# A fused attention and feed-forward kernel: the last input tile issued ahead of the first sends, and new orders on all engines

## What was changed

Only the order tables change; the functions they name stay as they are, and so does all arithmetic. On the DMA queue the last x tile (`("load", 23)`) goes ahead of the two sends of the first feed. On the other engines many operations change places, and the products of zeros are put in other places: `idle` 65 before and 69 after, `idle_into` 25 and 23, `idle_free` 3 and 2, in the lines of the diff. A cut of the diff:

```diff
 SP_ORDER
-    ("load", 19), ("load", 20), ("load", 21), ("load", 22), ("send", 0, 0), ("send", 0, 1), ("load", 23),
+    ("load", 19), ("load", 20), ("load", 21), ("load", 22), ("load", 23), ("send", 0, 0), ("send", 0, 1),
     ("send", 1, 0), ("send", 1, 1), ("send", 2, 0), ("send", 2, 1), ("send", 3, 0), ("send", 3, 1), ("send", 4, 0),
...
 DVE_ORDER
-    ("maxima", 4), ("maxima", 5), ("norm1", 6), ("reduce", 22, 0), ("reduce", 22, 1), ("reduce", 23, 0),
-    ("reduce", 23, 1), ("high_part", 1, 4), ("context", 4), ("low_part", 1, 4), ("norm1", 7), ("maxima", 6),
-    ("scale_p", 7), ("context", 5), ("norm2", 4), ("high_part", 1, 5), ("low_part", 1, 5), ("maxima", 7),
-    ("norm2", 5), ("context", 6), ("join_out", 1), ("norm2", 6), ("context", 7), ("high_part", 2, 0),
+    ("join_out", 0), ("reduce", 20, 0), ("reduce", 20, 1), ("reduce", 21, 0), ("reduce", 21, 1), ("maxima", 4),
+    ("maxima", 5), ("reduce", 22, 0), ("reduce", 22, 1), ("norm1", 6), ("reduce", 23, 0), ("reduce", 23, 1),
+    ("high_part", 1, 4), ("high_part", 1, 5), ("context", 4), ("low_part", 1, 4), ("low_part", 1, 5), ("norm1", 7),
+    ("maxima", 6), ("scale_p", 7), ("context", 5), ("norm2", 4), ("norm2", 5), ("maxima", 7), ("context", 6),
+    ("join_out", 1), ("norm2", 6), ("context", 7), ("high_part", 2, 0), ("high_part", 2, 1), ("low_part", 2, 0),
...
 PE_ORDER
-    ("turn_u", 6), ("turn_uhat", 4), ("turn_probs", 7), ("apply_g2", 6), ("turn_uhat", 5), ("idle_free", 1, 2),
-    ("weigh", 7), ("idle_free", 1, 1), ("hidden", 2, 0), ("hidden", 2, 1), ("add_resid", 2), ("add_resid", 3),
+    ("turn_probs", 7), ("turn_uhat", 4), ("turn_uhat", 5), ("apply_g2", 6), ("idle_free", 1, 1), ("weigh", 7),
+    ("hidden", 2, 0), ("hidden", 2, 1), ("idle_free", 1, 1), ("add_resid", 2), ("add_resid", 3), ("turn_u", 7),
...
 ACT_ORDER
-    ("copy_uhat", 7), ("gelu", 3, 5), ("gelu", 4, 0), ("gelu", 4, 1), ("gelu", 4, 2), ("take_low", 3),
-    ("take_out", 3), ("gelu", 4, 3), ("gelu", 4, 4), ("gelu", 4, 5), ("take_low", 4), ("take_out", 4),
+    ("copy_uhat", 7), ("gelu", 3, 5), ("gelu", 4, 0), ("gelu", 4, 1), ("gelu", 4, 2), ("gelu", 4, 3), ("gelu", 4, 4),
+    ("gelu", 4, 5), ("take_out", 3), ("take_low", 3), ("take_low", 4), ("take_out", 4),
...
 POOL_ORDER
-    ("scale_p", 4), ("scale_p", 5), ("p_into_u", 4), ("low_part", 1, 0), ("low_part", 1, 1), ("low_part", 1, 2),
-    ("root1", 6), ("scale_p", 6), ("low_part", 1, 3), ("root1", 7), ("p_into_u", 5), ("p_into_u", 6), ("p_into_u", 7),
+    ("scale_p", 5), ("low_part", 1, 0), ("low_part", 1, 1), ("low_part", 1, 2), ("root1", 6), ("scale_p", 6),
+    ("low_part", 1, 3), ("p_into_u", 4), ("root1", 7), ("p_into_u", 5), ("p_into_u", 6), ("p_into_u", 7),
```

More of the change, by code:

```diff
@@ L136 @@
     ("centre",), ("reduce", 0, 0), ("reduce", 1, 0), ("reduce", 2, 0), ("reduce", 3, 0), ("reduce", 4, 0),
[L137 to L140, removed]
@@ L141 @@
-    ("context", 2), ("context", 3), ("reduce", 15, 0), ("norm2", 2), ("norm2", 3), ("reduce", 16, 0),
-    ("reduce", 17, 0), ("reduce", 18, 0), ("reduce", 18, 1), ("norm1", 4), ("norm1", 5), ("reduce", 19, 0),
-    ("reduce", 19, 1), ("join_out", 0), ("reduce", 20, 0), ("reduce", 20, 1), ("reduce", 21, 0), ("reduce", 21, 1),
-    ("maxima", 4), ("maxima", 5), ("norm1", 6), ("reduce", 22, 0), ("reduce", 22, 1), ("reduce", 23, 0),
-    ("reduce", 23, 1), ("high_part", 1, 4), ("context", 4), ("low_part", 1, 4), ("norm1", 7), ("maxima", 6),
@@ L146 @@
-    ("scale_p", 7), ("context", 5), ("norm2", 4), ("high_part", 1, 5), ("low_part", 1, 5), ("maxima", 7),
-    ("norm2", 5), ("context", 6), ("join_out", 1), ("norm2", 6), ("context", 7), ("high_part", 2, 0),
-    ("high_part", 2, 1), ("low_part", 2, 0), ("low_part", 2, 1), ("high_part", 2, 2), ("low_part", 2, 2),
-    ("high_part", 2, 3), ("low_part", 2, 3), ("high_part", 2, 4), ("norm2", 7), ("low_part", 2, 4),
-    ("high_part", 2, 5), ("low_part", 2, 5), ("scale_u", 7), ("high_part", 3, 0), ("high_part", 3, 1),
@@ L151 @@
[L151 to L155, removed]
+    ("reduce", 5, 0), ("norm1", 0), ("centre_basis",), ("norm1", 1), ("reduce", 6, 0), ("reduce", 7, 0),
@@ new lines @@
+    ("maxima", 0), ("maxima", 1), ("reduce", 8, 0), ("reduce", 9, 0), ("context", 0), ("reduce", 10, 0), ("norm1", 2),
+    ("reduce", 11, 0), ("stack_g2",), ("context", 1), ("stack_f",), ("norm1", 3), ("maxima", 2), ("norm2", 0),
+    ("norm2", 1), ("reduce", 12, 0), ("maxima", 3), ("reduce", 13, 0), ("reduce", 14, 0), ("context", 2),
+    ("context", 3), ("reduce", 15, 0), ("reduce", 16, 0), ("norm2", 2), ("norm2", 3), ("reduce", 17, 0),
+    ("reduce", 18, 0), ("reduce", 18, 1), ("norm1", 4), ("norm1", 5), ("reduce", 19, 0), ("reduce", 19, 1),
@@ new lines @@
+    ("high_part", 2, 2), ("low_part", 2, 1), ("low_part", 2, 2), ("high_part", 2, 3), ("norm2", 7),
+    ("low_part", 2, 3), ("high_part", 2, 4), ("low_part", 2, 4), ("high_part", 2, 5), ("low_part", 2, 5),
+    ("scale_u", 7), ("high_part", 3, 0), ("high_part", 3, 1), ("low_part", 3, 0), ("low_part", 3, 1),
+    ("high_part", 3, 2), ("join_out", 2), ("low_part", 3, 2), ("high_part", 3, 3), ("high_part", 3, 4),
+    ("low_part", 3, 3), ("low_part", 3, 4), ("high_part", 3, 5), ("low_part", 3, 5), ("high_part", 4, 0),
@@ L156 @@
+    ("low_part", 4, 0), ("high_part", 4, 1), ("low_part", 4, 1), ("high_part", 4, 2), ("low_part", 4, 2),
+    ("high_part", 4, 3), ("low_part", 4, 3), ("high_part", 4, 4), ("low_part", 4, 4), ("high_part", 4, 5),
+    ("low_part", 4, 5), ("join_out", 3), ("join_out", 4),
 )
@@ L158 @@
     ("warm", 4), ("turn_cw",), ("coefficients0",), ("idle", 3, 8), ("queries_keys",), ("idle", 3, 8),
[L159 to L182, removed]
@@ L183 @@
-    ("scores", 7), ("apply_g2", 5), ("weigh", 6), ("idle_into", 1, 1), ("project_hi", 1, 5), ("project_lo", 1, 5),
-    ("turn_u", 6), ("turn_uhat", 4), ("turn_probs", 7), ("apply_g2", 6), ("turn_uhat", 5), ("idle_free", 1, 2),
-    ("weigh", 7), ("idle_free", 1, 1), ("hidden", 2, 0), ("hidden", 2, 1), ("add_resid", 2), ("add_resid", 3),
-    ("turn_u", 7), ("hidden", 2, 2), ("turn_uhat", 6), ("hidden", 2, 3), ("project_hi", 2, 0), ("project_hi", 2, 1),
-    ("project_lo", 2, 0), ("project_lo", 2, 1), ("project_hi", 2, 2), ("hidden", 2, 4), ("apply_g2", 7),
@@ L188 @@
[L188 to L197, removed]
+    ("token_matrix",), ("idle", 3, 7), ("lane_matrix",), ("idle", 3, 7), ("sum_rows", 0, 0), ("idle", 3, 2),
@@ new lines @@
+    ("coefficients1", 0), ("idle", 3, 10), ("coefficients1", 1), ("idle", 3, 4), ("sum_rows", 0, 1), ("idle", 3, 6),
+    ("coefficients1", 2), ("bases",), ("idle", 3, 1), ("sum_rows", 1, 0), ("sum_rows", 1, 1), ("idle", 3, 3),
+    ("turn_basis",), ("idle", 7, 1), ("idle", 3, 1), ("idle", 7, 1), ("turn_phat", 0), ("gram_basis",),
+    ("idle", 7, 3), ("turn_phat", 1), ("scores", 0), ("idle", 3, 2), ("idle", 7, 1), ("scores", 1), ("idle", 7, 1),
+    ("idle", 3, 1), ("idle", 7, 1), ("idle", 3, 1), ("turn_probs", 0), ("idle", 3, 2), ("turn_probs", 1),
@@ new lines @@
+    ("weigh", 0), ("fold_f",), ("sum_rows", 2, 0), ("sum_rows", 2, 1), ("weigh", 1), ("idle", 3, 1), ("idle", 7, 3),
+    ("idle", 3, 5), ("sum_rows", 3, 0), ("turn_u", 0), ("sum_rows", 3, 1), ("turn_phat", 2), ("idle", 7, 2),
+    ("turn_u", 1), ("idle", 7, 3), ("scores", 2), ("add_resid", 0), ("apply_g2", 0), ("idle_into", 0, 2),
+    ("apply_g2", 1), ("idle_into", 0, 3), ("turn_phat", 3), ("idle_into", 0, 2), ("turn_probs", 2), ("scores", 3),
+    ("idle_into", 0, 4), ("weigh", 2), ("turn_uhat", 0), ("turn_uhat", 1), ("turn_probs", 3), ("idle_into", 0, 1),
@@ new lines @@
+    ("hidden", 0, 0), ("idle_into", 0, 4), ("weigh", 3), ("hidden", 0, 1), ("sum_rows", 4, 0), ("project_hi", 0, 0),
+    ("hidden", 0, 2), ("turn_u", 2), ("turn_u", 3), ("hidden", 0, 3), ("project_lo", 0, 0), ("project_hi", 0, 1),
+    ("project_lo", 0, 1), ("hidden", 0, 4), ("hidden", 0, 5), ("apply_g2", 2), ("apply_g2", 3), ("project_hi", 0, 4),
+    ("project_hi", 0, 3), ("project_hi", 0, 2), ("project_lo", 0, 2), ("project_lo", 0, 3), ("sum_rows", 4, 1),
+    ("sum_rows", 5, 0), ("sum_rows", 5, 1), ("idle_into", 0, 1), ("project_lo", 0, 4), ("turn_uhat", 2),
@@ new lines @@
+    ("turn_uhat", 3), ("idle_into", 0, 1), ("project_hi", 0, 5), ("project_lo", 0, 5), ("hidden", 1, 0),
+    ("hidden", 1, 1), ("add_resid", 1), ("idle_into", 1, 1), ("hidden", 1, 2), ("project_hi", 1, 0), ("turn_phat", 4),
+    ("idle_into", 1, 1), ("turn_phat", 5), ("project_hi", 1, 1), ("idle_into", 1, 1), ("scores", 4), ("scores", 5),
+    ("sum_rows", 6, 0), ("sum_rows", 6, 1), ("hidden", 1, 3), ("project_hi", 1, 2), ("turn_probs", 4),
+    ("project_lo", 1, 0), ("project_lo", 1, 1), ("project_lo", 1, 2), ("hidden", 1, 4), ("hidden", 1, 5),
@@ new lines @@
+    ("idle_into", 1, 1), ("weigh", 4), ("sum_rows", 7, 0), ("sum_rows", 7, 1), ("turn_phat", 6), ("idle_into", 1, 1),
+    ("project_hi", 1, 4), ("project_hi", 1, 3), ("turn_probs", 5), ("turn_u", 4), ("scores", 6), ("weigh", 5),
```

(53 more changed lines are left out.)

## The program it belongs to

```python
pooled = x.reshape(Bb, Cc, n, K, n, K).sum(axis=(3, 5))
h = jnp.einsum('bcij,ce->bije', pooled, channel_weights).reshape(Bb, n * n, EMBED)   # 64 x 196 x 192
h = h + attention(layernorm(h))       # qkv = h @ W_qkv + b, softmax(q k / sqrt(192)) v
h = h + ffn(layernorm(h))             # gelu(h @ W0 + b0) @ W1 + b1, W0 and W1 mixed from masks
```

## Baseline

| what | before |
|---|---|
| median of 2 runs | 107.61 us (107.46 to 107.77) |
| profiled execution, its own time | 107.82 us |
| its span, slowest core (core 0) | 106.0 us |
| spans of the 8 cores | 104.1 to 106.0 us |
| PE / DVE / ACT / POOL busy | 92% / 74% / 48% / 51% |
| HBM read / written | 21.08 / 1.20 MB |
| granted TensorE clock, core 0 | 0.993 of full speed |

### Profiler output for the unedited kernel

The page is one execution under the profiler, slowest core; times in us unless marked ns, Lnnn a source line. Parts: engine busy times, 40 slices in busy tenths (PEclk is TensorE's granted clock), DMA queues, the critical chain, the costliest instruction groups (busy, mean ns, idle before and its releaser), DMA issues.

```text
span 106.0 us, 2123 instructions; the slowest of 8 cores (104.1 to 106.0 us)
## 1 busy us (share of the span) xinstructions
PE 97.5 (92%) x758; PEld 87.0 (82%) x758; DVE 78.8 (74%) x175; ACT 50.5 (48%) x129; POOL 54.3 (51%) x127
## 2 busy tenths in 40 slices
PE   5999999999999999999999988988899999999920
PEld 3349999998989789999989866976888899999920
DVE  1412657855989989799999997986888388979830
ACT  4001020002246241565975739899655994485620
POOL 7940000004997018999999998975199720300000
PEclk9999999999999999999999999999999999999997
DMA  3889999999999999999999998940000110003111
GB/s 68 190 225 296 289 322 326 303 355 340 264 367 387 317 311 340 323 330 342 348 327 353 345 323 327 242 137 5 0 0 6 67 46 0 0 0 117 40 33 49
DMA packets 5129, 22.42 MB, mean 211 GB/s; under 512 B 623, under 2 KB 1711, under 8 KB 5118
## 3 DMA queue, kind: packets, MB, share of 16 engines
q1 hardware_dynamic: 5092, 22.19, 65.6%
q10 hardware_dynamic: 26, 0.09, 0.5%
HBM read 21.08 MB, written 1.20 MB: 210 GB/s over the span
## 4 chain that ended last, share of the span: by engine, by line
PE 55%; POOL 30%; issue 6%; ACT 4%; ACTq 0%; POOLq 0%
PE ps L618 52%; POOL h_lo L1142 9%; POOL inv_std L1108 4%; POOL inv_std L1132 3%; POOL w_f L1096 2%; POOL phat_split L429 1%; PE ps L783 1%; POOL phat_split L426 1%; POOL phat_tok L418 1%; POOL uhat_split L440 1%; PE ps L766 1%; ACT L1021 1%; POOL phat_split L427 1%; POOL u_split L1123 1%; POOL u_split L1127 1%
## 5 line engine op out<-in xcount | busy, mean ns | idle before, releaser
L532 DVE TENSOR_REDUCE pooled<-xs 128x98 f32<-128x1568 f32 (+1 forms) x30 | 42.8, 1452 | 10.2 <-DMA xs<-x 10.2
L618 PE MATMUL ps<-nothing 128*128 128x120 f32 (+1 forms) x226 | 37.0, 302 | 1.3 <-POOL nothing L1055 1.3
L618 PEld LDWEIGHTS ps<-nothing 128*128 128x128 f32 x226 | 30.0, 195 | 4.4 <-issue 2.7
L618 PE MATMUL ps<-h_hi,w_parts 128*128 128x392 f32 (+1 forms) x90 | 23.0, 325 | 0.0
L618 PE MATMUL ps<-h_lo,w_parts 128*64 128x392 f32 (+3 forms) x60 | 17.5, 316 | 0.0
L1021 ACT ACTIVATE h_f<-ps 128x392 f32<-128x392 f32 (+1 forms) x30 | 12.8, 436 | 7.1 <-PE ps L618 5.3
L618 PEld LDWEIGHTS ps<-h_hi,w_parts 128*128 128x128 f32 x90 | 15.0, 190 | 0.8 <-ACT h_hi L1023 0.2
L1123 POOL TENSOR_TENSOR u_split<-p_tok,zero 98x48 fp32r<-98x48 f32 x8 | 2.2, 272 | 24.4 <-ACT p_tok L962 24.4
L1142 POOL TENSOR_TENSOR h_lo<-h_f,h_hi 128x392 fp32r<-128x392 f32 x10 | 10.1, 1039 | 0.3 <-ACT h_hi L1023 0.3
L618 PEld LDWEIGHTS ps<-h_lo,w_parts 128*64 128x64 f32 (+1 forms) x60 | 9.6, 162 | 0.5 <-POOL h_lo L1142 0.2
L1132 POOL TENSOR_TENSOR inv_std<-var,minus_half 98x2 f32<-98x2 f32 x8 | 6.1, 774 | 5.6 <-DVE var L581 5.1
(11 more groups left out here) (127 smaller groups left out, 151.5 us busy)
## 6 DMA issues: line engine op xcount, KB each, us to landing
xs<-x SPq DMA_DIRECT2D x24, 784.0 KB, 25.8
out<-out_a SPq DMA_DIRECT2D x3, 196.0 KB, 2.1
w0t<-wfc SPq DMA_DIRECT2D x1, 576.0 KB, 21.8
w_f<-wproj SPq DMA_DIRECT2D x1, 576.0 KB, 25.8
wqkv_sb<-wqkv SPq DMA_DIRECT2D x1, 432.0 KB, 4.8
out<-out_b SPq DMA_DIRECT2D x3, 98.0 KB, 3.5
out<-out_a SPq DMA_DIRECT2D x2, 98.0 KB, 1.8
out<-out_b SPq DMA_DIRECT2D x2, 49.0 KB, 2.6
```

Of the source, the lines that this page charges most:

```text
L532: dve.tensor_reduce(pooled[:, g, at], xs[:, g % XBUFS, at], AX.X, ALU.add).then_inc(reduced, 1)
L618: return pe.matmul(o, a, b, start=start, stop=stop)
```

## Forecast, written ahead of the run

Input stream (DMA) sets the pace to about 66 us, PE the end from 72 us. The last sum ending 1.1 us earlier, with most of that arriving, gives a 0.9 us gain: 106.7 us, range 105.6 to 108.0 us.

## On the chip

The edit cost 1.2% of the run time.

| | before | after |
|---|---|---|
| median time | 107.73 us (10 runs) | 109.4 us (11 runs) |
| ratio | | 1.0121, 95% interval 1.0077 to 1.0165 |
| profiled execution: its time, its span | 107.82 us, 106.0 us (core 0) | 109.4 us, 107.6 us (core 5) |
| mean span of a core, clock 0.985 or more | 105.27 us (156 spans) | 106.23 us (89 spans) |

The account below looks back on a forecast made before the run.

Parts of the forecast that it names:

- The tile: Input stream's end: last tile issued ahead of the sends lands some 3 us earlier; last sum ends 73.3 instead of 74.44 us.
- the wait of 0.85 us: DVE's wait until 72.60 us for the last tile, queued behind the two sends of the first feed.
- most of the 1.1 us of the last image arrives: Last sum to kernel end: most of the 1.1 us arrives as 0.9 us gain; the rest is lost, PE being 94% busy.
- The products of zeros: PE, 56 to 87 us: they take 3.8 us, of which the change drops one or two, 0.3 to 0.6 us.
- The other side: 36 to 72 us: in-order list holds a wait ahead of ready work; PE loses 1 to 1.5 us, tail shifts: 108.8 us.

## Review

### Why the prediction was wrong

The forecast was 106.7 us (105.6 to 108.0), a gain of 0.9 us; measured were 109.4 us, a ratio of 1.0121 (1.0077 to 1.0165).

**The main cause.** On VectorE, the split of one more hidden block (block 5 of feed 1, high and low part) was moved ahead of the first normalisation of image 7, the last image. From the end of the last sum to that normalisation it took 3.4 us instead of 1.6 us; PE then waited 0.54 us for the image's split rows, and as PE has almost no slack behind 72 us, the whole tail moved. With these two operations put back alone, the mean span of a core (over all runs, without spans below a clock of 0.985) fell from 106.23 to 105.66 us (before: 105.27), that is 0.57 of the 0.96 us lost. PE's start on the split rows then came 0.67 us earlier, and its last product 0.65 us earlier, counted from the gelu table load of feed 0 on ScalarE; all that PE did between the load and that start was unchanged. Moved alone in the old kernel, the two raised the mean span from 105.27 to 105.77 us, with a ratio of 1.013 (1.0036 to 1.0224).

**The tile (right in kind, too large).** I expected that the last tile, issued ahead of the sends, lets the last sum end 1.1 us earlier. Counted from the gelu table load of feed 0, it ended 21.95 us behind it in the mean of the cores instead of 22.80: 0.85 us earlier. But the tile moved alone brings 0.35 us of that (22.45), and the other new orders the rest. The tile moved alone is worth 0.20 us of a core's mean span, and put back in the changed kernel it costs 0.33 us. I had read the wait of 0.85 us from core 0, the worst; four other cores waited 0.26 to 0.56 us and three not at all. For core 0 the size was right: from the table load to the last product it took 50.81 us, and with the tile moved alone seven cores took 49.60 to 49.67 us.

**The step that failed** is "most of the 1.1 us of the last image arrives, since its attention must come before its hidden blocks". It took the way from the last sum to the end as given. The diff, though, changes what VectorE does right behind the last sum: the two lines show `("high_part", 1, 5)` and `("low_part", 1, 5)` ahead of `("norm1", 7)`, and a copy and a subtraction of these blocks take 0.35 and 0.56 us. From the last sum to the last product before took 27.07 to 27.24 us and after 28.62 to 28.67 us: 1.5 us longer, against a last sum 0.85 us earlier. With the two operations put back it took 27.74 to 27.99 us, so they make up 0.7 of the 1.5 us.

**The held copy.** Of the delay on VectorE, 1.0 us is one copy of 1.36 us instead of 0.36 us, held while GpSimd made a low part. The Trainium skill, page "Advanced Engine Details and Errata", section "VectorE Performance Modes", says that VectorE's second SBUF port is shared with GpSimd, and that instructions of GpSimd and two-port instructions of VectorE block each other. The trace agrees that a copy and GpSimd block each other: 1.357 us against a median of 0.364 us, with its end 0.2 us behind the end of GpSimd's low part; that the copy is a two-port instruction no run here shows. But it was the smaller share: in the old kernel the same move, with no copy held at all, lengthened the way from the last sum to the last product from 27.24 us at most to 27.80 to 27.86 us, some 0.6 us, nearly as much as the 0.7 us that undoing it in the changed kernel gave back.

**The products of zeros (right in size, and no gain seen).** One or two fewer between 56 and 87 us were forecast to drop 0.3 to 0.6 us. They did drop (4.06 to 3.64 us on two comparable cores), but PE's idle time there rose from 1.35 to 2.81 us. That removed filler only lengthened the waits is my reading; no run changed the products of zeros alone.

**The other side.** I named a wait ahead of ready work between 36 and 72 us, by which PE loses 1 to 1.5 us, with 108.8 us. Such waits exist (0.24 and 0.69 us at 54 and 59 us, for gelu results). With the PE order that has the larger one put back, the mean span stayed at 106.30 us, as PE waited for others instead. Yet the traces show a loss of 0.41 us in that stretch: ScalarE's copy of feed 0's finished product, which waits for PE, starts 12.05 to 12.10 us after the gelu table load on all eight cores of before, and 12.47 to 12.52 us after the change. So the other side was right in kind, with less than half of the size that I gave it; the larger loss lay behind 72 us.

**What stays open.** Of the 0.96 us, and of the 0.2 to 0.3 us that the tile gives back, about 0.6 us is not assigned by a run: 106.23 - 105.07 = 1.16 us between the changed kernel and the one with the tile moved alone, less 0.57 us. Of it, 0.28 us lies behind the gelu table load of feed 0 (49.91 us with the parts put back, 49.63 us with the tile moved alone to the old orders). The traces place its start in feed 0: the 0.41 us named above is the same with the parts put back (12.46 to 12.49 us). From there it goes down ScalarE's list: the copy of image 7's sums, for which that image's first normalisation now waits 0.52 us, starts 24.17 us after the load instead of 23.77. Which move in feed 0 does it, no run tells; undoing the 0.69 us wait there did not. A run with the old tables of PE, ScalarE and GpSimd beside the new ones of VectorE and the DMA queue took 114.98 us and could not tell, since the tables only work together. The other 0.3 us is not seen in the profiled executions, where the table load starts 51.3 us into the span in the mean of the cores, before and after.

### What to carry to other kernels

When a diff reorders in-order lists, follow the last item of the input from its arrival to the end, and count on each engine what the new order puts in front of it; work for an earlier stage moved ahead of it costs most of its length where TensorE has no slack behind (here 0.75 us of VectorE's time cost a core 0.5 us). Read the gain of a removed wait from all cores, not from the slowest. Compare two schedules by when the same product starts, counted from a common event, and not by the sum of TensorE's idle time, which hardly moved (2.81 and 2.68 us) when 0.66 us came back. And a wait that is taken away in the middle of a schedule may be worth nothing: look at which wait stands behind it.

### What the runs showed of the hardware

A copy on VectorE of 128 x 392 from float32 to fp32r took 0.36 us alone and 1.34 to 1.36 us when it began just ahead of a GpSimd operation of 1.03 us, on every core of the changed kernel's profile. With the tile put back behind the sends, five cores began theirs later, while that operation ran: it took 0.68 to 1.17 us and ended 0.21 to 0.22 us behind GpSimd's end each time. The hold goes the other way too: with one PE order of feed 0 put back, three cores ran the copy first in 0.36 us, and the GpSimd operation beside it took 0.64 or 0.65 us instead of 0.40.

The granted clock can fall on one core and not on its neighbour with the same work. Core 5 after, the slowest of its execution, busy time by stretch of 1 us (PE, PEld, DVE, ACT, POOL, then granted clock, DMA share, GB/s):

```profile
77.00:78.00 1.00, 0.69 (x6) 0.58 (x4) 0.68 (x4) 0.69 (x2) 0.92 (x5) 1.00 0.00 0
78.00:79.00 1.00, 0.78 (x8) 0.69 (x8) 0.86 (x7) 0.18 (x1) 0.92 (x6) 1.00 0.00 0
79.00:80.00 1.00, 1.00 (x7) 0.89 (x6) 0.38 (x3) 0.73 (x3) 0.92 (x4) 0.67 0.06 16
80.00:81.00 1.00, 1.00 (x7) 0.95 (x6) 0.23 (x2) 0.28 (x1) 0.84 (x4) 0.50 0.00 0
```

Core 7 after, the same work 1.35 us later:

```profile
78.35:79.35 1.00, 0.69 (x6) 0.57 (x4) 0.68 (x4) 0.69 (x2) 0.92 (x5) 1.00 0.00 0
79.35:80.35 1.00, 0.78 (x8) 0.69 (x8) 0.86 (x7) 0.19 (x1) 0.92 (x6) 1.00 0.00 0
80.35:81.35 1.00, 1.00 (x8) 0.70 (x7) 0.37 (x3) 0.77 (x3) 0.92 (x4) 1.00 0.06 16
```

Behind gaps of the same size (PE busy 0.69 and 0.78), core 5 went to half clock, the 1.2 GHz level, until 86 us and ended 2.3 us later than its neighbours, counted from its table load (52.87 against 50.6 us); core 7 stayed at 2.4 GHz. The Trainium skill, page "TensorE: Matmul & The Clock Gate", section "Part 1: The HAM clock gate", says that the gate follows how busy TensorE was of late, by observation that is not tied to the kernel's start; that fits two cores with equal gaps and unequal clocks, but no run here shows the mechanism. I had first put a share of a core's loss on this. The counts per core give it no support: 7 of 96 spans after and 12 of 168 before had a clock below 0.985. By execution it was 6 of 12 and 7 of 21, too few to tell whether the time of the slowest core carries a share. With VectorE's and the DMA queue's new tables beside the old ones of the other engines, where PE had longer gaps (1.34 and 0.98 us), it was 19 of 40 spans.
